# The first chunk of a four-layer kernel: weights and quantised rows turned by DMA instead of TensorE, and new orders on five queues

## The chip, the cores and the metric

The kernel runs on one core of a Trainium2 chip. The metric is the device time of one execution in microseconds (us), the median of several runs. The engines are TensorE (PE: matmuls, and PEld: its weight loads), VectorE (DVE), ScalarE (ACT) and GpSimd (POOL); SyncE (SP) issues nearly all DMAs. Each runs its own list of instructions in order and waits on semaphores.

## The reference

Four layers follow each other on x of shape (64, 32, 512): batch, heads, length. Cut to what matters:

```python
def _L0_cond_ref(u, ..., D, length):            # a state-space convolution
    K = _get_kernel(log_dt, C, log_A_real, A_imag, Lq)
    y = irfft(rfft(u, 2 * Lq) * rfft(K, 2 * Lq)) + u * D[:, None]
    return y * mask                             # mask: position < length of the batch row
def _fake_quant_lastdim(x):
    s = jnp.maximum(jnp.max(jnp.abs(x), -1, keepdims=True) / 127.0, 1e-08)
    return jnp.clip(jnp.round(x / s), -127.0, 127.0) * s
def _L0_ffn_ref(y, gamma, beta, w1, b1, w3, b3):
    h = _layernorm(y, gamma, beta)
    h = einsum('bti,oi->bto', _fake_quant_lastdim(h), _fake_quant_lastdim(w1)) + b1
    h = jax.nn.gelu(h, approximate=False)
    return einsum('bti,oi->bto', _fake_quant_lastdim(h), _fake_quant_lastdim(w3)) + b3

x = x + _L0_ffn_ref(_L0_cond_ref(x, ...), ...)
x = x + _L1_ffn_ref(_L1_cond_ref(x, ...), ...)  # gated experts' LoRA; weight from bit planes
x = x + _L2_ffn_ref(_L2_cond_ref(x, ...), ...)  # per-batch adapters; experts by query and key
x = x + _L3_ffn_ref(_L3_cond_ref(x, ...), ...)  # a 32x32 weight per batch row; LoRA sum
```

The two weights w1 and w3 are 512x512 and are quantised row by row in the kernel, as are the rows of x in layer 0.

## The kernel before

The 2048 rows (32 heads times 64 batch rows) are cut into four chunks of 512 rows (8 heads), each chunk into four row tiles of 128 rows (`NJ` = 4, index j) and the length of 512 into four blocks of 128 (`KD` = 4, index k or o). Chunk c's layers 1 and 2 run together with chunk c + 1's layer 0 in a function `pair`; the pairs follow each other, the middle ones in a loop. Ahead of the first pair stands a prologue, written out by hand for every engine, which makes the shared weights and takes chunk 0 through layer 0. The change is in the prologue.

The work of the prologue, in the order of its dependences:

- SP loads the inputs. DVE and ACT compute the convolution kernels of the first 8 heads (`angles`, `waves`, `factors`, `kernels(0)`, `kernel_skip`), SP writes them to DRAM (`write_kernels`) and reads them back as Toeplitz blocks (`load_toeplitz`, L269 to L274, 128 x 2 x 512 f32, two heads each) into two buffers `toep`. TensorE convolves (`conv`, L1276) row tile j from block j into the PSUM banks `YB[0]` and `YB[1]` in turn. The kernels of the other 24 heads (`rest`) come later in the prologue.
- DVE masks a row tile and takes its statistics (`masked`, L811 to L815), POOL makes the reciprocal deviation (`norms_of`, L364 and L366; it waits first for the rows gamma, beta, b1), DVE normalises and finds the row's scale (`norm`, L825 to L820), ACT rounds by adding a large constant (`t1`, L496), DVE clips and takes the constant off (`clip`, L832).
- The quantised rows have to be turned so that the 512 columns lie on the partitions. In chunk 0 TensorE does it with an identity (`turn1`, four matmuls into the bank `TB`) and ACT evicts the result to `qT` (`dq1`, L534). In chunks 1 to 3 a transposing DMA on SP's queue does it (`turn_rows`, L280).
- TensorE multiplies with the quantised w1 (`g1`), DVE scales (`scaled`, L857), POOL adds b1 (L372, with two gathers by indirect DMA behind each), ACT takes the GELU (L500), DVE finds the new scales (`gelu_max`), ACT rounds (`t2`), DVE clips, the rows are turned again (`turn2`, `dq2`), and TensorE multiplies with w3 (`g2`). DVE adds x (`x1_sum`, L867 and L868), ACT and DVE split the sum in two f16 parts, and the first pair opens with the products by M1 (L1168).
- w1 and w3 are each scaled, rounded (`rounded_weight`, ACT L442), clipped (`clipped_weight`, DVE L791), turned by TensorE (`turned_weight`, L1183, 16 transposes each) and evicted by ACT with the constant taken off (`integer_weight`, L449) to `w1q` and `w3q`.
- Beside this TensorE makes the adapters' rows (`adapters`), the weight from the bit planes (`w2`), and the products `m1` and `bw` (f32, 128x512), which ACT and DVE evict as f16 parts (`m1_hi`, `m1_low`).

The queues' orders are the hand-written lists. DVE's before the rows, and TensorE's around them, are:

```python
weight_scale(0)
angles(rest, T - HC)
clipped_weight(0)
...
weight_scale(1)                     # waits for w3
...
v.wait_ge(ld["rows"], 48)
masked(0, 0), masked(0, 1)

conv(0, 0), conv(0, 1)              # TensorE
weight_scales()
for k in range(2):
    for m in range(KD):
        m1(k, m)
turned_weight(1)
conv(0, 2), conv(0, 3)
```

## Time and profile before

| | |
|---|---|
| median of 3 runs | 453.08 us (452.77 to 455.25) |
| the profiled execution | 455.86 us, its span 454.0 us |
| mean granted clock of TensorE | 0.966 |
| busy in the span | PE 410.5 us, DVE 337.3, ACT 181.0, POOL 84.8 |

The profile covers one execution. Its span runs from the first to the last instruction, and its own time is a little longer than the span. A time in a row is us from the span's start. A row of the timeline tells when a group of instructions started, how long it took, and in brackets how long the engine had been idle before it and what released it. The clock is a share of 2.4 GHz; its lower level, 0.50, is 1.2 GHz.

### The profile page before, as it was taken

How to read it: one execution, taken by the hardware profiler on the slowest of the kernel's cores; microseconds unless marked ns; L12 is line 12 of the kernel's file. 1: busy time of each engine (PE TensorE's matmuls, PEld its weight loads, DVE VectorE, ACT ScalarE, POOL GpSimd, SP SyncE). 2: the span in 40 equal slices, each digit the busy share in tenths (PEclk: the TensorE clock that was granted, in tenths of full speed). 3: DMA queues.
4: the chain of work that ended last, by engine and by line, in shares of the span. 5: the costliest groups of instructions: out<-in, count | busy, mean ns of one | idle time of the engine just before them, and what ended most of it. 6: DMA issues, size and time to landing. Idle time of an engine off the chain costs nothing.

```text
span 454.0 us, 7901 instructions
## 1 busy us (share of the span) xinstructions
PE 410.5 (90%) x3080; PEld 218.5 (48%) x3080; DVE 337.3 (74%) x761; ACT 181.0 (40%) x289; POOL 84.8 (19%) x92
## 2 busy tenths in 40 slices
PE   0469959789997999999999999999999999999995
PEld 0336523346455554545555454645544555344441
DVE  7895496787899967779885959987697944456564
ACT  3756525647226553121665312276231153221111
POOL 0000148100320310012040001125730000033433
PEclk9986976999998999999999999999999999999998
DMA  7966814281101114120012420111330000087762
GB/s 238 421 214 239 239 65 121 64 287 58 56 1 25 25 35 151 47 95 13 15 24 53 155 80 35 24 23 27 82 124 0 1 3 0 2 162 175 150 162 92
DMA packets 48813, 42.94 MB, mean 95 GB/s; under 512 B 32752, under 2 KB 34832, under 8 KB 48144
## 3 DMA queue, kind: packets, MB, share of 16 engines
q1 hardware_dynamic: 47632, 40.18, 30.1%
q0 software_dynamic: 1152, 2.36, 2.0%
q8 instruction: 19, 0.31, 0.3%
q14 instruction: 10, 0.08, 0.1%
HBM read 30.92 MB, written 4.28 MB: 78 GB/s over the span
## 4 chain that ended last, share of the span: by engine, by line
PE 67%; DVE 22%; ACT 5%; issue 4%; DMA 0%; POOLq 0%; POOL 0%; DVEq 0%
PE out L1168 34%; PE row L1168 8%; PE row L1276 7%; PE misc L1168 6%; PE row L1161 4%; PE out L1161 3%; DVE mid L867 2%; DVE mid L868 2%; DVE small L818 1%; ACT mid L515 1%; PE turned L1168 1%; DVE mid L978 1%; DVE row_tiles L826 1%; DVE row_tiles L825 1%; PE out L1183 1%
## 5 line engine op out<-in xcount | busy, mean ns | idle before, releaser
L1168 PE MATMUL out<-mid,M 128*128 128x512 f16 x192 | 44.3, 379 | 1.8 <-DVE mid L887 1.6
L1168 PE MATMUL row<-row_tiles,X 128*128 128x512 f16 x192 | 44.4, 379 | 1.1 <-DVE X L983 1.1
L496 ACT ACTIVATE row_tiles<-row_tiles,cst,small 128x512 f32<-128x512 f32 x32 | 25.9, 809 | 46.1 <-DVE small L820 45.7
L364 POOL TENSOR_TENSOR small<-small,cst 128x1 f32<-128x1 f32 x16 | 7.3, 454 | 193.1 <-DVE small L815 193.1
L1168 PE MATMUL out<-Wqk,mid 128*128 128x512 f16 x192 | 42.9, 379 | 0.4 <-DVE mid L951 0.2
L1168 PE MATMUL out<-mid,Wc 128*128 128x512 f16 x192 | 42.8, 379 | 0.0
L1168 PE MATMUL out<-mid,Wf 128*128 128x512 f16 x192 | 42.7, 379 | 0.0
L400 POOL TENSOR_TENSOR mid<-mid,gamma_row 128x512 f32<-128x512 f32 x16 | 20.3, 1270 | 95.7 <-DVE mid L1147 95.7
L1276 PE MATMUL row<-toeplitz,x_in_chunk 128*64 128x512 f32 (+3 forms) x256 | 37.3, 445 | 0.0
L372 POOL TENSOR_TENSOR row_tiles<-row_tiles,b_row 128x512 f32<-128x512 f32 x16 | 21.0, 1318 | 68.7 <-DVE row_tiles L857 68.6
L1168 PEld LDWEIGHTS row<-row_tiles,X 128*128 128x128 f16 x192 | 18.5, 98 | 24.7 <-DVE X L983 2.1
L1168 PEld LDWEIGHTS out<-mid,M 128*128 128x128 f16 x192 | 17.9, 98 | 25.4 <-DVE mid L887 3.4
L1168 PEld LDWEIGHTS out<-Wqk,mid 128*128 128x128 f16 x192 | 18.6, 98 | 23.4 <-DVE mid L951 1.5
L1168 PEld LDWEIGHTS out<-mid,Wc 128*128 128x128 f16 x192 | 18.3, 98 | 21.8 <-DVE mid L927 0.6
L1168 PEld LDWEIGHTS out<-mid,Wf 128*128 128x128 f16 x192 | 18.6, 98 | 20.8
L1276 PEld LDWEIGHTS row<-toeplitz,x_in_chunk 128*64 128x64 f32 x256 | 17.4, 139 | 21.0 <-issue 18.7
L1139 DVE SCALAR_TENSOR_TENSOR toeplitz<-row,toeplitz 128x512 f16<-128x512 f32 x16 | 11.0, 690 | 20.1 <-ACT toeplitz L649 20.1
L649 ACT ACTIVATE toeplitz<-row 128x512 f16<-128x512 f32 x16 | 9.6, 597 | 40.6 <-PE row L1168 40.6
L1201 PE MATMUL out<-small,M 32*128 32x64 f16 x128 | 7.5, 235 | 18.1 <-ACT M L424 15.4
L818 DVE TENSOR_REDUCE small<-row_tiles 128x1 f32<-128x512 f32 x32 | 21.8, 682 | 1.2 <-ACT row_tiles L500 0.7
L515 ACT ACTIVATE mid<-mid 128x512 f16<-128x512 f32 x16 | 10.1, 630 | 30.6 <-DVE mid L868 30.6
L1161 PE MATMUL row<-w1q,qT 128*128 128x512 bf16 x64 | 18.7, 428 | 2.1 <-ACT qT L534 2.1
(257 smaller groups left out, 771.3 us busy)
## 6 DMA issues: line engine op xcount, KB each, us to landing
toeplitz<-s_kernels SPq DMA_DIRECT2D x16, 512.0 KB, 4.0
x_in_chunk<-xT SPq DMA_DIRECT2D x16, 256.0 KB, 3.5
out<-mid SPq DMA_DIRECT2D x16, 256.0 KB, 2.6
X<-w SPq DMA_DIRECT2D x2, 1024.0 KB, 9.6
mid<-masks_p SPq DMA_DIRECT2D x2, 1024.0 KB, 13.1
mid<-masks_n SPq DMA_DIRECT2D x2, 1024.0 KB, 15.5
Wf<-AsN SPq DMA_DIRECT2D x1, 1024.0 KB, 7.7
X<-Wc SPq DMA_DIRECT2D x1, 1024.0 KB, 8.0
```

The source lines that it names most:

```text
L372: G.tensor_tensor(YM[:, j, :], YM[:, j, :], bb1[:, :], ALU.add).then_inc(sem["v_ready"], 1)
L400: G.tensor_tensor(osb[:, t % 4, :], osb[:, t % 4, :], bb3[:, :], ALU.add).then_inc(sem["rows_biased"], 1)
L496: A(YM[:, j, :], YM[:, j, :], Id, bias=magic, scale=scale[:, j:j + 1]).then_inc(done, 1)
L515: A(xhl[:, 0, o, :], x1T[:, o, :], Cp, scale=SX1).then_inc(sem["x1_hi"], 1)
L649: A(phl[:, t % 2, 0, :], YB[t % 2][:, :], Cp, scale=1.0 / SW).then_inc(sem["p_hi"], 1)
L818: link(V.tensor_reduce(am[:, j:j + 1], YM[:, j, :], AX.X, ALU.max, apply_absolute_value=True))
L867: link(STT(x1T[:, o, :], (YB[0], YB[1], U, TB)[o][:, :], wsc[:, 4 + o:5 + o], SB, Mu, Mu))
L868: STT(x1T[:, o, :], x1T[:, o, :], vec[:, V_B3 + o:V_B3 + o + 1], xTc[:, o, :], A, A).then_inc(sem["x1_ready"], 1)
L1139: STT(phl[:, t % 2, 1, :], YB[t % 2][:, :], 1.0 / SW, phl[:, t % 2, 0, :], Mu, Su).then_inc(sem["p_lo"], 1)
L1161: return P.matmul(o, lhsT, rhs, start=start, stop=stop)
L1168: last = P.matmul(o, lhsT(a), rhs(b), start=start and n == 0, stop=stop and n == NP)
L1276: last = P.matmul(YB[j % 2][64 * s:64 * s + 64, 0:D - 128 * k], xTc[:, k, n:n + B], toep[:, j % 2, s, 128 * k:D], start=k == 0, stop=k == ...
```

## The change

- *Turning.* The weights' integers are made by ACT from the clipped f32 values in SBUF (`wint`, bf16), and four transposing DMAs a weight on SP's queue turn them (`turn_weight`). Chunk 0's rows are clipped by DVE in place, made integers by ACT (`integer_row`), and turned by `turn_rows` as in the other chunks. TensorE's and ACT's part in turning goes; the counts in `turned_rows` move up by one chunk.
- *Toeplitz blocks.* Blocks 2 and 3 of chunk 0 get buffers of their own, laid over `qT` and `w3q`, and all four are issued in a row.
- *SP's order.* w1 goes behind the masks; gamma, beta and b1 behind the Toeplitz blocks; w1's turnings before the small weights; WcT and WqkT, which overwrite w3's and w1's staging buffers, behind all turnings.
- *Orders of ACT, DVE and TensorE.* Below, in the diff. The scale of w3 and the condition index (`cidx`) go from before chunk 0's rows to within and behind them; all four convolutions stand ahead of the M1 products; the w2 evictions stand ahead of w1's rounding.
- Waits: some loads share a semaphore (`small`, `lora`); POOL's wait for the second index goes behind its loop.

```diff
+        first_toep = [toep[:, 0], toep[:, 1]] + [w[:, :, :].rearrange("p k n -> p (k n)").bitcast(fp32).rearrange(
+            "p (s n) -> p s n", s=2) for w in (qT, w3q)]
+        wint = [mid(4 * i, 4, bf16).rearrange("p (o n) -> p o n", o=KD) for i in range(2)]
...
-            return (c - 1) * 64 + (32 * stage + 16 * (j // 2 + 1))
+            return c * 64 + (32 * stage + 16 * (j // 2 + 1))
...
-            sp.dma_start(w1n, w1.rearrange(kp, p=128)).then_inc(ld["w1"], 16)
             for i in range(2):
                 half = slice(16 * i, 16 * i + 16)
                 sp.dma_start(planes[:, 0, half], masks_p[:, half]).then_inc(sem["masks"][i], 16)
                 sp.dma_start(planes[:, 1, half], masks_n[:, half]).then_inc(sem["masks"][i], 16)
-            for i, dst in enumerate((gam, bet, bb1)):
-                sp.dma_start(dst[:, :], rows[i:i + 1, :].to_broadcast([128, D])).then_inc(ld["rows"], 16)
+            sp.dma_start(w1n, w1.rearrange(kp, p=128)).then_inc(ld["w1"], 16)
...
+            def turn_weight(i):
+                for o in range(KD):
+                    sp.wait_ge(sem["wq_int"], 4 * i + o + 1)
+                    sp.dma_start_transpose((w1q, w3q)[i][:, :, 128 * o:128 * o + 128], wint[i][:, o, :]
+                                           ).then_inc(sem["wq_turned"][i], 16)
...
-            load_toeplitz(0, (0, 1), first=True)
+            load_toeplitz(0, range(NJ), first=True)
+            for i, dst in enumerate((gam, bet, bb1)):
+                sp.dma_start(dst[:, :], rows[i:i + 1, :].to_broadcast([128, D])).then_inc(ld["rows"], 16)
             sp.dma_start(wcn, Wc1.rearrange(kp, p=128)).then_inc(ld["wcn"], 16)
             sp.dma_start(w3n, w3.rearrange(kp, p=128)).then_inc(ld["w3"], 16)
-            load_toeplitz(0, (2, 3), first=True)
+            turn_weight(0)
             sp.dma_start(bl1, Bl1.rearrange(kp, p=128)).then_inc(ld["bl1"], 16)
...
+            turn_rows(0, sem["clip1"])
+            turn_rows(0, sem["clip2"], (0, 1))
+            turn_weight(1)
+            turn_rows(0, sem["clip2"], (2, 3))
+            sp.dma_start(stage[1], WcT.rearrange(kp, p=128)).then_inc(ld["wc"], 16)
             sp.dma_start(stage[0], WqkT.rearrange(kp, p=128)).then_inc(ld["wqk"], 16)
...
# ACT
+            def integer_weight(i, outs=range(KD)):
+                for o in outs:
+                    act.wait_ge(sem["wq_clipped"], 4 * i + o + 1)
+                    A(wint[i][:, o, :], (w1n, w3n)[i][:, o, :], Id, bias=nmagic).then_inc(sem["wq_int"], 1)
+            def integer_row(j, slot_free, clipped, done):
+                if slot_free:
+                    act.wait_ge(sem["turned"][j % 2], slot_free)
+                act.wait_ge(clipped, j + 1)
+                A(YQ[:, j % 2, :], YM[:, j, :], Id, bias=nmagic).then_inc(done, 1)
...
+            kernels(0)
+            act.wait_ge(sem["w2_bits"], 1)
+            w2_rows(0), w2_rows(1), w2_rows(2), w2_rows(3)
+            for n in range(8, 12):
+                adapters(n)
+            rounded_weight(0)
+            for n in range(12, 16):
+                adapters(n)
             integer_weight(0)
...
+            t1(0, 0)
+            waves(1, rest)
+            i1(0)
+            act.wait_ge(sem["sw_ps"], 1)
+            A(sw1[:, :], U[:, :], Cp).then_inc(sem["sw_row"], 1)
+            t1(0, 1), i1(1)
             m1_hi(0)
+            t1(0, 2), i1(2)
             t1(0, 3)
+            rounded_weight(1)
+            i1(3)
             m1_hi(1)
+            gelu(0, 0), t2(0, 0), gelu(0, 1), i2(0), t2(0, 1)
+            integer_weight(1, (0, 1))
+            gelu(0, 2)
+            m1_hi(2)
+            i2(1)
+            integer_weight(1, (2, 3))
+            gelu(0, 3), t2(0, 2), i2(2)
+            t2(0, 3)
             act.wait_ge(sem["bw_ps"], 1)
             A(BW[:, 0, :], U[:, :], Cp, scale=SM1).then_inc(sem["bw_hi"], 1)
+            i2(3)
             m1_hi(3)
+            kernels(1), kernels(2)
...
# DVE, from clipped_weight(0) on
+            masked(0, 0), masked(0, 1)
             v.wait_ge(ld["rows"], 48)
+            norm(0, 0)
+            for i in range(KD):
+                step(TS(gx[:, i, :], ident, wsc[:, i:i + 1], None, Mu))
...
+            masked(0, 2), first_clip1(0), norm(0, 1), masked(0, 3), first_clip1(1), norm(0, 2)
+            weight_scale(1)
+            first_clip1(2), norm(0, 3)
+            m1_low(0)
+            scaled(0, 0), first_clip1(3), scaled(0, 1)
             clipped_weight(1)
+            factors(1, rest, T - HC)
+            gelu_max(0, 0), scaled(0, 2), gelu_max(0, 1), first_clip2(0), scaled(0, 3)
             m1_low(1)
+            first_clip2(1), gelu_max(0, 2)
+            first_clip2(2), gelu_max(0, 3)
+            m1_low(2)
+            first_clip2(3)
...
# TensorE, from w2 on
+            for n in range(8, 12):
+                adapters(n)
             pe.wait_ge(sem["k_copied"], 1)
+            conv(0, 0, True), conv(0, 1, True)
+            for n in range(12, 16):
+                adapters(n)
+            conv(0, 2, True), conv(0, 3, True)
             weight_scales()
+            m1(0, 0), m1(0, 1), m1(0, 2), m1(0, 3)
+            g1(0, 0, True)
+            m1(1, 0), m1(1, 1)
+            g1(0, 1, True)
+            m1(1, 2), m1(1, 3)
+            g1(0, 2, True)
+            m1(2, 0), m1(2, 1)
+            g1(0, 3, True)
+            m1(2, 2), m1(2, 3), bw(0), bw(1), bw(2), bw(3), m1(3, 0), m1(3, 1), m1(3, 2), m1(3, 3)
+            kernels(1), kernels(2)
+            row_scales(0)
             pe.wait_ge(sem["sw_row"], 1)
             g2(0, 0, True), g2(0, 1)
```

## Rows read from the trace of the kernel before

**Rows 1.** Busy time by stretches: us, busy us (instructions) by engine, PE clock, DMA share, GB/s.
```profile
60.00:80.00 20.00, 15.23 (x46) 6.06 (x47) 15.32 (x33) 9.31 (x14) 13.80 (x14) 0.66 0.27 78
```

**Rows 2.** Timeline of TensorE to the first pair: start us, us, what, [idle before <-releaser].
```profile
26.68 1.91 PE L1161 MATMUL out<-mid,small 128*32 128x512 fp8e4 x32 [1.76 <-DMA mid<-masks_n]
...
39.02 5.60 PE L1276 MATMUL row<-toeplitz,x_in_chunk 128*64 128x512 f32 x32
...
54.26 4.53 PE L1276 MATMUL row<-toeplitz,x_in_chunk 128*64 128x512 f32 x32
...
62.41 1.89 PE L1161 MATMUL row<-w1q,qT 128*128 128x512 bf16 x4 [0.69 <-ACT qT L534]
...
97.41 7.93 PE L1168 MATMUL out<-mid,M 128*128 128x512 f16 x36 [1.62 <-DVE mid L887]
```

**Rows 3.** Timeline of DVE to the first pair.
```profile
24.92 2.27 DVE L783 TENSOR_REDUCE small<-X 128x4 f32<-128x2048 f32 x1
...
32.88 1.42 DVE L791 TENSOR_SCALAR X<-X 128x512 f32<-128x512 f32 x4
...
40.77 2.29 DVE L783 TENSOR_REDUCE small<-X 128x4 f32<-128x2048 f32 x1 [5.42 <-DMA X<-w]
...
44.02 0.68 DVE L811 TENSOR_TENSOR row_tiles<-row,length_mask 128x512 f32<-128x512 f32 x1
...
56.68 0.69 DVE L811 TENSOR_TENSOR row_tiles<-row,length_mask 128x512 f32<-128x512 f32 x1 [5.63 <-PE row L1276]
...
58.24 0.73 DVE L825 SCALAR_TENSOR_TENSOR row_tiles<-row_tiles,small,gamma_row 128x512 f32<-128x512 f32 x1
...
60.78 0.41 DVE L832 TENSOR_SCALAR row_integers<-row_tiles 128x512 bf16<-128x512 f32 x1
...
66.95 1.63 DVE L826 SCALAR_TENSOR_TENSOR row_tiles<-row_tiles,small,beta_row 128x512 f32<-128x512 f32 x1
...
82.41 1.75 DVE L714 TENSOR_TENSOR Wc<-Wc,Wqk 128x1536 f32<-128x1536 f32 x1
...
85.73 0.68 DVE L818 TENSOR_REDUCE small<-row_tiles 128x1 f32<-128x512 f32 x1
...
86.71 0.43 DVE L832 TENSOR_SCALAR row_integers<-row_tiles 128x512 bf16<-128x512 f32 x1
...
93.67 0.75 DVE L867 SCALAR_TENSOR_TENSOR mid<-row,small,mid 128x512 f32<-128x512 f32 x1 [0.17 <-issue]
```

**Rows 4.** Timeline of the SP queue: start us, us of issuing, what.
```profile
9.80 0.51 SPq L297 DMA_DIRECT2D gamma_row<-rows  x1
...
29.20 0.89 SPq L274 DMA_DIRECT2D toeplitz<-s_kernels  x2
...
398.27 6.76 SPq L342 DMA_TRANSPOSE Wc<-X  x5
```

**Rows 5.** DMA issues by tile: count, KB, median us to landing (gamma: first 30 us).
```profile
toeplitz<-s_kernels SPq DMA_DIRECT2D x16, 512.0 KB, 4.0
...
X<-WqkT SPq DMA_DIRECT2D x1, 1024.0 KB, 8.0
...
qT<-row_integers SPq DMA_TRANSPOSE x24, 2.5
...
gamma_row<-rows SPq DMA_DIRECT2D x1, 256.0 KB, 16.0
```

**Rows 6.** Busy time in stretches of 4 us, columns as in rows 1.
```profile
36.00:40.00 4.00, 4.00 (x19) 3.06 (x19) 0.00 (x0) 3.40 (x6) 0.00 (x0) 0.50 0.99 373
...
140.00:144.00 4.00, 4.00 (x74) 3.61 (x71) 3.42 (x7) 3.90 (x7) 0.00 (x0) 0.57 0.09 19
```

**Rows 7.** Tile qT, 120 to 200 us: ns of one, min/median/max, first and last start.
```profile
L280 SPq DMA_TRANSPOSE qT<-row_integers x8: 1189/1190/1292, 137.1 to 170.0; - x8
```

**Rows 8.** Timeline of ACT: w1's four roundings, then one row's rounding.
```profile
27.64 2.93 ACT L442 ACTIVATE X<-X,cst,small 128x512 f32<-128x512 f32 x4 [5.11 <-DVE small L785]
...
69.73 0.81 ACT L496 ACTIVATE row_tiles<-row_tiles,cst,small 128x512 f32<-128x512 f32 x1 [2.83 <-DVE small L820]
```

More of the change, by code:

```diff
@@ L229, in build @@
         sem["masks"] = [semaphore(f"masks{i}") for i in range(2)]
+        sem["wq_turned"] = [semaphore(f"weight_turned{i}") for i in range(2)]
         sem["turned"] = [semaphore(f"rows_turned{i}") for i in range(2)]
@@ L233, in build @@
         sem["x3_turned"] = [semaphore(f"x3_turned{i}") for i in range(4)]
+        sem["first_toep"] = [semaphore(f"first_toep{j}") for j in range(2)]
         sem["stored"] = [semaphore(f"stored{i}") for i in range(4)]
@@ L240, in build @@
         KB = ((YB[0], 0, 8), (ZB[0], 8, 24), (ZB[1], 24, 32))
-        TURNED = (ZB, (U, ZB[2], ZB[3], TB))
-        ARRIVED = [ld[n] for n in ("wr", "a1", "wc", "wqk", "a2", "wf", "bm")]
+        ARRIVED = [(ld[n], 48 if n == "small" else 16) for n in ("small", "small", "wc", "wqk", "small", "wf", "bm")]
         def x3(s, o, c):
@@ L269, in load_toeplitz, with turn_rows @@
                 for j in pairs:
-                    if not first or j >= 2:
+                    if not first:
                         sp.wait_ge(sem["y_ready"], c * NJ + (j - 1))
                     src = bass.AP(ktoe.tensor, (c * HC + 2 * j) * KPAD, [[1, 128], [KPAD, 2], [1, D]])
-                    sp.dma_start(toep[:, j % 2, :, :], src).then_inc(sem["toep"][j % 2], 16)
-            def turn_rows(c, ready):
-                for j in range(NJ):
+                    if first:
+                        sp.dma_start(first_toep[j], src).then_inc(sem["toep" if j < 2 else "first_toep"][j % 2], 16)
+                    else:
+                        sp.dma_start(toep[:, j % 2, :, :], src).then_inc(sem["toep"][j % 2], 16)
+            def turn_rows(c, ready, tiles=range(NJ)):
+                for j in tiles:
                     sp.wait_ge(ready, c * NJ + (j + 1))
@@ L827, in norm @@
                 scales(j, s1, rs1, sem["rs1_ready"])
-            def clip(c, j, ready, done):
-                v.wait_ge(ready, c * NJ + (j + 1))
-                TS(YQ[:, j % 2, :], YM[:, j, :], MAGIC - QMAX, MAGIC, ALU.max, Su).then_inc(done, 1)
             def clip_both(c, j, ready, done):
@@ L1253, in _ @@
                 w2(i)
-            for n in range(8, 16):
-                adapters(n)
-            turned_weight(0)
             def weight_scales():
@@ L1263, in weight_scales, with conv @@
                 last.then_inc(sem["sw_ps"], 1)
-            def conv(c, j):
-                pe.wait_ge(sem["toep"][j % 2], c * 32 + (16 * (j // 2) + 16))
+            def conv(c, j, first=False):
+                if first:
+                    pe.wait_ge(sem["toep" if j < 2 else "first_toep"][j % 2], 16)
+                else:
+                    pe.wait_ge(sem["toep"][j % 2], c * 32 + 16 * (j // 2))
                 if j >= 2:
@@ L1276, in conv @@
                         last = P.matmul(YB[j % 2][64 * s:64 * s + 64, 0:D - 128 * k], xTc[:, k, n:n + B],
-                                        toep[:, j % 2, s, 128 * k:D], start=k == 0, stop=k == KD - 1)
+                                        (first_toep[j] if first else toep[:, j % 2])[:, s, 128 * k:D], start=k == 0, stop=k == KD - 1)
                 last.then_inc(sem["y_ready"], 1)
-            def turn(c, j, bank, ready, drained, free, done):
-                pe.wait_ge(ready, c * NJ + (j + 1))
-                if free:
-                    pe.wait_ge(drained, c * NJ + free)
-                for k in range(KD):
-                    last = mm(bank[:, 128 * k:128 * k + 128], YQ[:, j % 2, 128 * k:128 * k + 128], idb[:, :], True, True)
-                last.then_inc(done, 1)
-            def turn1(c, j):
-                turn(c, j, TB, sem["clip1"], sem["q1_drained"], j, sem["q1_tr"])
-            def turn2(c, j):
-                if j == 1:
-                    pe.wait_ge(sem["g1_scaled"], c * NJ + NJ)
-                turn(c, j, (TB, YB[1])[j % 2], sem["clip2"], sem["q2_drained"], max(j - 1, 0), sem["q2_tr"])
             def g1(c, j, first=False):
-                if first:
-                    pe.wait_ge(sem["q1_drained"], j + 1)
-                else:
-                    pe.wait_ge(sem["turned"][j % 2], turned_rows(c, 0, j))
+                if first and j == 0:
+                    pe.wait_ge(sem["wq_turned"][0], 64)
+                pe.wait_ge(sem["turned"][j % 2], turned_rows(c, 0, j))
                 if j < 2:
@@ L1319, in g2 @@
             def g2(c, o, first=False):
-                if o == 0 and not first:
+                if first:
+                    pe.wait_ge(sem["wq_turned"][1], 64)
+                if o == 0:
                     pe.wait_ge(sem["g1_scaled"], c * NJ + NJ)
```

163 lines of the change are left out of this document (37 added, 126 removed).

## The prediction

> **What bounds the kernel now.** I read the page first, then busy time by stretches, then the timelines of TensorE, DVE, ACT and the SP queue up to the opening of the first pair, because every edit lies ahead of it except waits that keep their meaning. Shortly before it no engine is full: from 60 to 80 PE is busy 15.2 of 20 us, DVE 15.3, ACT 9.3, and PE's mean clock is 0.66 [rows 1]. The opening itself is the first M1 matmul, at 97.41 [rows 2]. So the prologue is a chain of handovers, and its length, not an engine's load, is what an order can change. On DVE the reader is to see two long stalls, 5.42 us until w3 has landed and 5.63 us until the third convolution [rows 3]. Chunk 0's rows begin at 44.02, and 53.4 us later the pair opens. I forecast when these rows begin and how long that chain is now.
>
> **The change, part by part.**
>
> *Loads and the start of the rows.* w1 now goes out behind the four mask loads, and the three broadcast rows behind the Toeplitz blocks. The same five megabytes lead the queue, so the last of them lands when the last mask did: TensorE waited for it until 26.68 [rows 2]. I take 26.7 for w1. The ends are 24.92, when DVE comes free for it, and 29.20, when the SP queue got past everything ahead of the first Toeplitz issue [rows 3, 4]. From there DVE needs w1's scale and the angles, 32.88 - 24.92 = 8.0, and four clips, 1.4 [rows 3]: 26.7 + 9.4 = 36.1. The scale of w3 with its stall and the condition index no longer stand ahead of the rows, so these could begin 7.9 us before 44.02.
>
> *Four Toeplitz blocks at once.* The kernels' write no longer lies behind the rows; I issue the first block at 26.8 instead of 29.20, and 4.0 us later [rows 5] it is there: 30.8. Blocks three and four get buffers of their own, which by itself I cost at nothing, since TensorE reached them only behind eight f32 products and w3's turning; that they now come earlier in its order takes the 5.63 us stall away. Two convolutions take 4.53 us at the full clock (2.4 GHz) and took 5.60 as the clock came back [rows 2]. From 36 to 40 TensorE stood at 0.50 (1.2 GHz) although it was busy 4.00 of 4 us [rows 6]; short waits lay before that stretch, 1.76 us for the masks among them [rows 2]. The new order leaves it waiting for the first block, so I take half clock: 4.5 us each, done at 35.3 and 39.9. DVE's first row tile takes 58.24 - 56.68 = 1.6 [rows 3] and then waits 2.2 us; at full clock that wait is nothing. Both ends stay in the range.
>
> *gamma, beta and b1* must land before the first norm, on DVE and on POOL. They were queued before anything else was left to wait for; now 2 MB of Toeplitz blocks stand ahead of them. Those 2.75 MB take 7.4 us from 26.8 at the 373 GB/s of [rows 6] and 11 us at two thirds of it, and some 2 us to land: 36 to 40. Masked(0, 1) ends at 41.5, so I cost this at nothing; uncovered, each us late is a us.
>
> *Row tiles.* From 39.9 DVE runs masked(0, 1) 1.6, four norms of 60.78 - 58.24 = 2.5, two more masked tiles 3.1, three clips 1.1, w3's scale 2.6 (2.29 and its two small companions) and four diagonal products, which I put at 1.1, under the 1.4 of four tiles four times as wide [rows 3]: 19.7 us, with handovers 60.0. The transposing DMAs of w1 and of rows 0 to 2 lie beside this: SP holds each for 1.19 us and it lands 2.5 us after its issue [rows 5, 7], and DVE first reads a g1 result after norm(0, 3). The sixteen groups of turnings on TensorE and their sixteen evictions by ACT go. In their place ACT gets sixteen passes from SBUF to bf16. I cost such a pass at 0.7, near 2.93 / 4 and below a row's rounding, 0.81 [rows 8]; the trace has no such form, 0.6 to 0.8 is possible and moves the sum by half a us.
>
> *From the last scale to the last turning.* Here ACT and DVE alternate, and ACT's in-order queue has w3's rounding ahead of row 3's integers and of the first GELU. From 60.0: round 0.8, four weight roundings 2.9, last weight clip 0.4, factors 85.73 - 82.41 = 3.3, scales of the first GELU row 86.71 - 85.73 = 1.0 [rows 3, 8], at 68.4. Then round 0.8, GELU 0.7, scales 1.0, clip 0.4, integers 0.7, round 0.8, two weight passes 1.4, GELU 0.7, M1 eviction 0.6, integers of row 1 0.7: 76.2. What waits behind: SP turns row 1, then w3's four blocks, then rows 2 and 3, in that order. The last turning is issued after six others, 76.2 + 6 x 1.19 = 83.4, and lands at 85.9. Its integers come from ACT at about 82.6, so SP decides, by 0.8.
>
> *To the pair.* g2(0, 0) needs that landing. TensorE has had little to do by then, so I cost it at half clock, as the four-matmul group at 62.41 did: 1.9 [rows 2], 87.8. From DVE's first sum to the pair it is 97.41 - 93.67 = 3.7 [rows 2, 3]: 91.6. Chunk 0's bias adds on POOL still meet DVE: one second norm step took 1.63 [rows 3], about 0.9 more than its neighbours. That could strike the factors three times (2.6) or not more than before (0); I add 0.5: 92.1. WcT and WqkT are now issued only at 84.6, behind the turnings. Such a load lands in 8.0 us [rows 5], so by 93.1; ACT reads them behind chunk 0's four x1 conversions, the last of which comes well after the opening. That hides them; without that cover it is 1 us. From the opening on all is as before.
>
> Sum: 97.4 - 92.1 = 5.3 us. The profiled execution took 455.86 us, its span 454.0 and 1.9 around it; it lies 2.8 above the median of the runs. Against its own time the sum gives 450.6, against the median 453.08 it gives 447.8.
>
> **The rivals.**
>
> *The clock stays up.* The two convolutions then end at 35.3 (2.2 less) and g2(0, 0) takes 1.0 (0.9 less): opening at 89.0, 444.7. For it: TensorE has w2 and adapters nearly up to the first block. Against: from 140 to 144 TensorE was as busy, and the clock was 0.57 there too [rows 6].
>
> *The gain is eaten at the seam.* TensorE's M1, Bl1 and kernel products are done near 74, and up to 86 it has only the row scales. If the low clock lasts some 10 us there (it stood all through 36 to 40 and came back only in the convolutions that took 5.60), it reaches from 86 to 96; the first pair's 36 products of 7.93 us [rows 2] then lose 4.4 / 2 = 2.2, and if POOL strikes the factors at the full 2.6 as well, 4.3 of the 5.3 are gone: 452.1. Against: 0.57 over 140 to 144 means only some 3.4 us at half clock.
>
> *gamma, beta and b1 come late.* If the blocks move at half the rate of [rows 6], the rows land at 43 or later, POOL's two steps follow, and the first norm starts near 44 instead of 41.5: 450.3. For it: they are behind four blocks. Against: gamma, issued at 9.80 behind all masks, was there 16.0 us later, at 25.8 [rows 4, 5], 0.9 before the last mask. The Trainium skill (DMA: Bandwidth & Descriptors, Queues, rings and completion order) says that each DMA engine takes its descriptors in ring order. By it the rows get nothing until the blocks have been read, an estimate of 450.3 if these are slow and 447.8 if not. The trace agrees only roughly: gamma overtook by 0.9 us.
>
> *The turnings run one after another: slower.* Eight turnings of rows and eight of weights stand in SP's in-order queue. The 24 of the other chunks were spread out, each waiting for a clip, so their 1.19 us was seen without a neighbour in flight. If each had to land before the next starts, six pitches at the end cost 2.5 instead of 1.19: 7.9 more, opening at 100.0, 455.7. It decides from 2.5 us a turning (5.3 + 2.3 to lose over six). Against: at 398.27 five turnings of wider tiles left in 6.76 us, 1.35 each [rows 4].
>
> **How the numbers follow.** What a measurement of this kernel can tell from no change is about 0.5%, 2.3 us. My forecast, 447.8, has 0.46, with 445.8 to 450.5 as its own range (w1 1.8 earlier or 2.5 later, no collision or all). The clock staying up has 0.14, the seam 0.16, late rows 0.07, slow turnings 0.15, and 0.02 is for what I have not seen. Faster: 0.46 + 0.14 + 0.03 of the late rows + 0.01 = 0.64. Within 0.5%: 0.16 + 0.04 + 0.01 = 0.21. Slower: 0.15. The range holds all but the slow turnings, 444.5 to 453.5.
>
> **What would show it.** Right: masked(0, 0) near 36 and no DVE wait for w3; the second convolution's end near 40 at 0.50; the last row's rounding just before w3's roundings, near 60; seven turnings issued back to back at 1.2 us, the last ending near 84.6; the first M1 matmul near 92. Wrong: rows landing after 41; a turning that lands more than 3 us after its issue; ACT passes far from 0.7; DVE waiting several us for w1, or for a GELU; ACT waiting for WcT after the opening; an opening pair that has grown.

## The result and the profile after

The kernel after takes 448.71 us in the median of 4 runs (448.13 to 449.60), the kernel before in the same comparison 452.92 (452.62 to 455.25): a ratio of 0.989, 95% interval [0.9852, 0.9927]. The forecast was 447.8.

The profiled execution of after took 449.24 us, its span 447.4. The first pair opens at 91.10 instead of 97.41 [rows 2], 6.3 us earlier; what follows takes 356.3 us where it took 454.0 - 97.41 = 356.6. So 6.3 of the 6.6 us between the two spans lie ahead of the opening. The profiled executions differ by 6.6 us and the medians by 4.2, because that of before lay 2.9 above its median and that of after 0.5: executions of the kernel before fall either between 451.8 and 453.1, at a mean granted clock of 0.979 to 0.983, or between 454.8 and 456.0, at 0.966 to 0.970, and the profiled one is of the latter.

TensorE's timeline of after (start, time taken, line, operation, tiles; in brackets the idle time before and what ended it):

```profile
31.62 6.22 PE L1277 MATMUL row<-toeplitz,x_in_chunk 128*64 128x512 f32 x32 [3.14 <-issue]
...
38.70 2.37 PE L1277 MATMUL row<-qT,x_in_chunk 128*64 128x512 f32 x16
40.91 2.32 PE L1277 MATMUL row<-w3q,x_in_chunk 128*64 128x512 f32 x16
...
78.57 1.16 PE L1179 MATMUL turned<-cst,small 128*128 128x128 f32 x8 [3.04 <-DVE small L834]
85.10 3.57 PE L1179 MATMUL row<-qT,w3q 128*128 128x512 bf16 x8 [5.37 <-DMA qT<-row_integers]
88.46 1.91 PE L1179 MATMUL misc<-qT,w3q 128*128 128x512 bf16 x4
...
91.10 7.93 PE L1186 MATMUL out<-mid,M 128*128 128x512 f16 x36
```

The first two convolutions take 6.22 us together and all four are done by 43.2; the fourth of them came at 58.8 before [rows 2]. The last long wait of the prologue is the 5.37 us before 85.10, and a transposing DMA ends it. Four stretches of it by granted clock (stretch; length, PE busy and its instructions; clock; DMA share; GB/s):

```profile
32.00:36.00 4.00, 4.00 (x20) 0.57 1.03 375
36.00:40.00 4.00, 4.00 (x56) 1.00 1.06 389
...
84.00:88.00 4.00, 2.90 (x7) 0.50 0.76 230
88.00:92.00 4.00, 4.00 (x15) 0.71 1.05 389
```

SP's queue, DVE, and POOL's bias adds:

```profile
48.45 27.40 SPq L286 DMA_TRANSPOSE qT<-row_integers  x6
75.89 5.22 SPq L310 DMA_TRANSPOSE w3q<-mid  x4
81.16 2.58 SPq L286 DMA_TRANSPOSE qT<-row_integers  x2
```

```profile
27.20 2.29 DVE L808 TENSOR_REDUCE small<-X 128x4 f32<-128x2048 f32 x1 [2.21 <-DMA X<-w]
...
36.51 0.69 DVE L825 TENSOR_TENSOR row_tiles<-row,length_mask 128x512 f32<-128x512 f32 x1
...
38.06 0.66 DVE L825 TENSOR_TENSOR row_tiles<-row,length_mask 128x512 f32<-128x512 f32 x1
...
39.61 0.75 DVE L839 SCALAR_TENSOR_TENSOR row_tiles<-row_tiles,small,gamma_row 128x512 f32<-128x512 f32 x1
...
43.06 0.69 DVE L825 TENSOR_TENSOR row_tiles<-row,length_mask 128x512 f32<-128x512 f32 x1
...
61.62 1.74 DVE L739 TENSOR_TENSOR Wc<-Wc,Wqk 128x1536 f32<-128x1536 f32 x1
...
63.87 2.03 DVE L741 TENSOR_TENSOR BG<-Wc,mid 128x384 f32<-128x384 f32 x1
...
66.41 0.68 DVE L832 TENSOR_REDUCE small<-row_tiles 128x1 f32<-128x512 f32 x1
...
71.82 1.62 DVE L860 TENSOR_SCALAR row_tiles<-row_tiles 128x512 f32<-128x512 f32 x1 [0.29 <-ACT row_tiles L509]
...
87.08 0.75 DVE L880 SCALAR_TENSOR_TENSOR mid<-row,small,mid 128x512 f32<-128x512 f32 x1 [3.02 <-PE row L1179]
```

```profile
64.20 1.27 POOL L386 TENSOR_TENSOR row_tiles<-row_tiles,b_row 128x512 f32<-128x512 f32 x1
...
71.86 1.28 POOL L386 TENSOR_TENSOR row_tiles<-row_tiles,b_row 128x512 f32<-128x512 f32 x1
```

Both stalls of [rows 3], for w3 and for the third convolution, are gone: the four row tiles follow each other from 36.51. From 75.89 to 83.74 SP turns w3 and rows 2 and 3 without a pause, six turnings, 1.31 us from start to start (7.85 / 6), behind row 1's. That is the queue which the prediction took to be the one that decides.

### The profile page after: what moved, and what is told of

The parts are those of the page before. It is cut to its first block, busy times and chain, and to the rows that moved or that the text cites. A ratio compares the mean times of both kernels' runs of the same rounds, so it can differ in the third digit from the quotient of the medians.

```text
span 447.4 us, 7776 instructions
## 1 busy us (share of the span) xinstructions
PE 399.5 (89%) x3016; PEld 210.2 (47%) x3016; DVE 339.4 (76%) x760; ACT 182.1 (41%) x289; POOL 85.3 (19%) x92
## 4 chain that ended last, share of the span: by engine, by line
PE 53%; DVE 26%; ACT 7%; DMA 5%; issue 4%; SPq 3%; POOL 1%; POOLq 0%; DVEq 0%; ACTq 0%
PE out L1186 29%; PE row L1186 8%; PE misc L1186 5%; PE row L1277 5%; DMA X<-w 4%; PE row L1179 3%; DVE mid L881 2%; DVE mid L880 2%; DVE small L832 2%; DVE row_tiles L840 2%; DVE row_tiles L839 1%; ACT mid L528 1%; PE turned L1186 1%; DVE small L827 1%; DVE mid L991 1%
## 5 line engine op out<-in xcount | busy, mean ns | idle before, releaser
L1277 PE MATMUL row<-toeplitz,x_in_chunk 128*64 128x512 f32 (+3 forms) x224 | 33.4, 454 | 3.1 <-issue 3.1
L1157 DVE SCALAR_TENSOR_TENSOR toeplitz<-row,toeplitz 128x512 f16<-128x512 f32 x16 | 11.1, 692 | 20.1 <-ACT toeplitz L674 20.1
L1277 PEld LDWEIGHTS row<-toeplitz,x_in_chunk 128*64 128x64 f32 x224 | 16.2, 143 | 21.3 <-issue 19.1
L528 ACT ACTIVATE mid<-mid 128x512 f16<-128x512 f32 x16 | 10.1, 630 | 34.7 <-DVE mid L881 34.7
L1179 PE MATMUL row<-w1q,qT 128*128 128x512 bf16 x64 | 16.6, 390 | 7.4 <-DMA qT<-row_integers 7.0
L543 ACT ACTIVATE mid<-mid 128x512 f16<-128x512 f32 x16 | 10.0, 630 | 23.2 <-DVE mid L944 23.2
```

The costliest lines, as they stand in the source:

```text
L528: A(xhl[:, 0, o, :], x1T[:, o, :], Cp, scale=SX1).then_inc(sem["x1_hi"], 1)
L543: A(xhl[:, 0, o, :], x1T[:, o, :], Cp).then_inc(sem["x2_hi"], 1)
L1157: STT(phl[:, t % 2, 1, :], YB[t % 2][:, :], 1.0 / SW, phl[:, t % 2, 0, :], Mu, Su).then_inc(sem["p_lo"], 1)
L1179: return P.matmul(o, lhsT, rhs, start=start, stop=stop)
L1277: last = P.matmul(YB[j % 2][64 * s:64 * s + 64, 0:D - 128 * k], xTc[:, k, n:n + B], (first_toep[j] if first else toep[:, j % 2])[:, s, 128 ...
```

## The experiments

Each ran beside executions of the kernel before on the same chip. "Opening" is the first M1 matmul of the profiled execution. The median of the kernel before moved from 452.86 to 454.92 between the comparisons, so variants are set against each other by their own times, their ratios with intervals, and the steps in their traces.

| run | median us | ratio to before, 95% | opening |
|---|---|---|---|
| after | 448.71 | 0.989 [0.9852, 0.9927] | 91.10 |
| again (before, one execution) | 454.87 | | 96.42 |
| orders_only | 452.35 | 0.9969 [0.9935, 1.0003] | 93.53 |
| orders_blocks | 452.48 | 0.9958 [0.9923, 0.9992] | 96.23 |
| te_turn | 453.26 | 0.9984 [0.9956, 1.0012] | 94.96 |
| two_blocks | 453.98 | 0.9999 [0.9970, 1.0027] | 95.02 |
| double_turn | 453.92 | 1.0012 [0.9987, 1.0036] | 94.96 |
| warm | 452.17 | 0.9948 [0.9921, 0.9975] | 96.02 |
| early_w3 | 445.23 | 0.9823 [0.9766, 0.9880] | 87.02 |
| late_factors | 445.73 | 0.9851 [0.9812, 0.9891] | 87.28 |
| late_both | 448.45 | 0.9897 [0.9865, 0.9928] | 90.54 |
| late_gathers | 446.83 | 0.9828 [0.9774, 0.9882] | 88.72 |
| best | 443.52 | 0.977 [0.9733, 0.9807] | 85.33 |

**again**: the kernel before, unchanged.

> The kernel before, unchanged. Its first profiled execution took 455.86 us, 2.9 above the median of its runs, while the changed kernel's took 449.24, 0.5 above its median; so the two traces differ by 6.6 us and the medians by 4.2. Theory: the extra 2.4 us of the first profile lie in the prologue, where TensorE's clock stood at 0.50 from 64 to 72; a second execution nearer the median opens the first pair at 94.5 to 95.5 and has 356.6 us from there on. Rival: the opening is at 97.4 again, and what differs between executions lies behind it.

It took 454.87 us with the opening at 96.42: 0.99 less than the first profile in both. What differs between these two executions therefore lies in the prologue. Both took more than the median, so the opening of an execution near it was not seen, and the theory on it stays untested.

**orders_only**: of the change only the orders on TensorE, ACT, DVE and POOL; SP's queue, the two buffers and TensorE's turnings stay, and DVE still takes w3's scale and clips ahead of the third tile.

```diff
 conv(0, 0), conv(0, 1)                      # TensorE
+adapters(12), ..., adapters(15)
+turned_weight(0)
 weight_scales()
-m1(0, 0), ..., m1(1, 3)
-turned_weight(1)
 conv(0, 2), conv(0, 3)
+m1(0, 0), ..., m1(1, 3)
+turned_weight(1)
...
-weight_scale(1)                             # DVE, ahead of the rows
 masked(0, 0), masked(0, 1)
 v.wait_ge(ld["rows"], 48)
+norm(0, 0)
+weight_scale(1)
 clipped_weight(1)
```

> The kernel before with the new orders alone, as far as they go without the turning DMAs: the first two convolutions ahead of w1's turning, chunk 0's first norm ahead of w3's scale, the w2 evictions ahead of w1's rounding, the condition index late. TensorE still turns the weights and rows. Theory (the time came from the rows starting earlier, the chain behind them keeps its length of about 53.5 us): masked(0, 0) at 36 to 38 and the opening at 90 to 92, so 447 to 449 us. Rival (the turning DMAs shorten or loosen the chain, the orders alone do not): the opening at 95 or later, 451 to 453 us.

The rows begin at 37.10 instead of 44.02 [rows 3], and still only 0.3% came of it, with an interval that reaches 1. My theory that the orders were the gain fell: the third tile is masked at 50.61, since DVE works on w3 before it, and from the first row to the opening (93.53) it takes 56.4 us instead of 53.4.

**two_blocks**: the kernel after, but blocks three and four go into the two old buffers, issued behind w3's load once the first tiles are masked.

```diff
-load_toeplitz(0, range(NJ), first=True)
+load_toeplitz(0, (0, 1), first=True)
 ... rows, Wc1
 sp.dma_start(w3n, w3.rearrange(kp, p=128)).then_inc(ld["w3"], 16)
+load_toeplitz(0, (2, 3), first=True)        # each waits for its buffer
 turn_weight(0)
```

> The changed kernel with blocks 2 and 3 loaded into the two old buffers again, after w3's load is issued and after the convolution that frees each. Theory (a buffer of its own is worth nothing, as the prediction costs it): within 0.5 us of the changed kernel, 448.7. Rival (the blocks now stand behind Wc1 and w3 in a queue that was busy until 47 in the changed kernel, so the third convolution starts at 44 to 46 instead of 38.7, and DVE, which wants it at 43.06, waits): 451 to 452 us.

The whole gain is gone: 453.98 us is 5.3 above after, and more than the rival's 451 to 452. The third convolution on TensorE's timeline of two_blocks, and the third tile on DVE's:

```profile
30.93 6.19 PE L1272 MATMUL row<-toeplitz,x_in_chunk 128*64 128x512 f32 x32 [3.12 <-issue]
...
42.54 7.21 PE L1272 MATMUL row<-toeplitz,x_in_chunk 128*64 128x512 f32 x32 [4.47 <-DMA toeplitz<-s_kernels]
```

```profile
47.12 0.69 DVE L823 TENSOR_TENSOR row_tiles<-row,length_mask 128x512 f32<-128x512 f32 x1 [4.84 <-PE row L1272]
```

The convolution starts at 42.54 behind a wait for the block, where after has its third at 38.70. DVE waits 4.84 us for it and masks the third tile at 47.12 instead of 43.06. From there to the opening it takes 47.90 us, in after 48.04, so the wait for this block is the whole loss that the trace shows, 3.9 us at the opening.

**early_w3**: the kernel after; ACT makes w3's integers right behind the first GELU, and SP turns them ahead of rows 0 to 3 of the second layer.

```diff
-gelu(0, 0), t2(0, 0), gelu(0, 1), i2(0), t2(0, 1)
-integer_weight(1, (0, 1))
+gelu(0, 0)
+integer_weight(1)
+t2(0, 0), gelu(0, 1), i2(0), t2(0, 1)
 gelu(0, 2), m1_hi(2), i2(1)
-integer_weight(1, (2, 3))
...
-turn_rows(0, sem["clip2"], (0, 1))          # SP
 turn_weight(1)
-turn_rows(0, sem["clip2"], (2, 3))
+turn_rows(0, sem["clip2"])
```

> The changed kernel with w3's four integer passes on ACT ahead of the first rounding of the second stage, where ACT waited 3.4 us for DVE, and with w3's four turnings ahead of those of the GELU rows on SP's queue. Theory (the seven turnings at the end of SP's queue, 1.3 us each, set the opening; without w3's four in front the last row's turning waits only for its own integers): last turning issued at about 79.5 instead of 82.45, opening at 87.5 to 88.5, 445.5 to 446.5 us. Rival (DVE and ACT set it, the queue only looks like it): last turning within 1 us of 82.45 and 448 to 449 us.

The same work on every engine, the opening 4.1 us earlier, the median 3.5. SP's queue in it, and on ACT the rounding and the integers of row 3 (they are the last of the first and of the second layer):

```profile
64.07 5.85 SPq L310 DMA_TRANSPOSE w3q<-mid  x4
70.42 9.13 SPq L286 DMA_TRANSPOSE qT<-row_integers  x4
```

```profile
56.76 0.81 ACT L508 ACTIVATE row_tiles<-row_tiles,cst,small 128x512 f32<-128x512 f32 x1 [1.77 <-DVE small L833]
...
77.62 0.72 ACT L548 ACTIVATE row_integers<-row_tiles,cst 128x512 bf16<-128x512 f32 x1
```

The four rows' turnings now take 9.13 us, with pauses: SP waits for integers again, and ACT and DVE decide. Not all of the 4.1 us is SP's, because the edit moves four passes on ACT too. 0.7 us was there at the rounding of row 3, ahead of all that was moved (56.76, in after 57.48). Row 3's integers were ready at 78.34 instead of 80.82, a further 1.8 us: w3's passes no longer stand between the rows' on ACT, and of ACT's wait of 3.36 us for DVE ahead of the second rounding 0.93 is left. The 1.6 us that remain are what SP held row 3 for in after, from 80.82 to its issue near 82.5.

**double_turn**: the kernel after; each turning of w3 is issued twice.

```diff
 sp.dma_start_transpose((w1q, w3q)[i][:, :, 128 * o:128 * o + 128], wint[i][:, o, :]).then_inc(...)
+if i == 1:
+    sp.dma_start_transpose(spare[o], wint[i][:, o, :]).then_inc(...)
...
-pe.wait_ge(sem["wq_turned"][1], 64)
+pe.wait_ge(sem["wq_turned"][1], 128)
```

> The kernel after; each of w3's four turnings is issued twice, the second time into memory that nobody reads, and TensorE waits for all eight. Theory (SP's in-order queue sets the opening, and turnings of one size pass at one pitch of 1.30 us): four pitches later, 5.2 us, 453.9 us, the opening at 96.3, the seven turnings a row of eleven at 1.30 each. Rival 1 (they run beside each other and only the last one's landing counts): 449 us, the opening unchanged. Rival 2 (more turnings in flight land later each): more than 6.5 us, over 455 us, with a pitch above 1.5.

453.92 us, 5.2 above after, as the theory had it to a tenth. The opening is at 94.96 and not at the theory's 96.3 because the rows began 1.3 us earlier in this execution (35.19 against 36.51); from there the chain is 59.77 against 54.59 us, 5.2 longer. SP's queue in it:

```profile
74.56 1.29 SPq L310 DMA_TRANSPOSE w3q<-mid  x1
75.88 1.27 SPq L313 DMA_TRANSPOSE mid<-mid  x1
...
83.75 1.27 SPq L313 DMA_TRANSPOSE mid<-mid  x1
85.06 2.58 SPq L286 DMA_TRANSPOSE qT<-row_integers  x2
```

Ten turnings, 1.31 us from start to start.

**orders_blocks**: orders_only with the two blocks' own buffers.

```diff
-load_toeplitz(0, (0, 1), first=True)
+load_toeplitz(0, range(NJ), first=True)
...
-load_toeplitz(0, (2, 3), first=True)
```

> The kernel before with the new orders and with buffers of their own for Toeplitz blocks three and four; TensorE still turns the weights and rows and ACT still evicts them. It differs from the kernel after in the turnings alone. Theory (the turnings by DMA carry part of the gain, because they take sixteen products, sixteen evictions and their handovers out of the chain): slower than the kernel after by 1.5 to 4 us, 450 to 452.5 us, the opening 1.5 to 4 us later than its 91.1. Rival (orders and own buffers are the whole gain, and SP's pitch of 1.30 us eats what the DMA saves): the orders alone measured 452.35 and the own buffers were worth 5.3 us when they were taken out of the kernel after, so 447 us, the opening between 88 and 90, level with the kernel after or ahead of it. Third tile masked at 43 instead of 50.6 by both.

452.48 us against 452.35 for orders_only: with this order on DVE the buffers give nothing. Both forecasts of the third tile at 43 missed: it is masked at 51.05, again behind w3's clips, so block three's arrival did not matter. The time fits the theory, but since DVE's order differs as well, the run does not yet tell what the turnings are worth.

**te_turn**: orders_blocks with DVE's list as in after (w3 behind the rows). TensorE turns w1 behind the four convolutions, each row just before its g1 or between M1's products, and w3 behind the last g1. Its list, against that of after:

```diff
 conv(0, 2), conv(0, 3)                      # TensorE
+turned_weight(0)
 weight_scales()
 m1(0, 0), ..., m1(0, 3)
+turn1(0, 0)
 g1(0, 0)
...
+turn1(0, 3)
 g1(0, 3)
+turned_weight(1)
 m1(2, 0), m1(2, 1)
+turn2(0, 0)
 m1(2, 2), m1(2, 3), bw(0), bw(1)
+turn2(0, 1)
...
```

> All of the change's orders and the blocks' own buffers, DVE's list with w3 behind the rows included, but TensorE turns the weights and rows as before and ACT evicts them. Against the kernel after it differs in the turnings alone. Theory (orders and buffers together are the gain; turning by DMA saves nothing at the opening, because it puts a landing of 2.5 us and a pitch of 1.30 us where TensorE and ACT need about 1.9 us a row): 445.5 to 449.5 us, the opening between 88 and 91.5. Rival (the sixteen products with their evictions and handovers are what the DMA takes out of the chain): 450 to 453 us, the opening later than 92.5.

The time and the opening are the rival's (450 to 453 us, later than 92.5). The third tile is masked at 43.86, near after's 43.06, and still the kernel gains nothing. ACT's, DVE's and TensorE's timelines in te_turn:

```profile
44.81 2.42 ACT L455 ACTIVATE w1q<-out,cst 128x512 bf16<-128x512 f32 x4 [3.58 <-PE out L1197]
...
60.87 0.81 ACT L500 ACTIVATE row_tiles<-row_tiles,cst,small 128x512 f32<-128x512 f32 x1 [4.19 <-DVE small L822]
...
77.67 0.60 ACT L538 ACTIVATE qT<-turned 128x512 bf16<-128x512 f32 x1 [1.34 <-PE turned L1175]
```

```profile
47.96 0.43 DVE L834 TENSOR_SCALAR row_integers<-row_tiles 128x512 bf16<-128x512 f32 x1 [2.46 <-ACT row_tiles L500]
```

```profile
74.00 3.41 PE L1175 MATMUL out<-X 128*128 128x512 f32 x4 [3.47 <-ACT w3q L455]
```

Most of the loss comes early. ACT waits 3.58 us for w1's turnings, which TensorE reaches only behind the fourth convolution, evicts them, and only then rounds row 0, at 47.10 instead of 42.58. So DVE waits 2.46 us before row 0's clip, and row 3 is rounded at 60.87 instead of 57.48: 3.4 of the 3.9 us by which the pair opens later are lost there. Behind it TensorE waits 3.47 us until ACT has evicted w3 and the banks are free, and two evictions of rows wait 1.34 us each for turnings that stand behind a pair of f32 products; but from row 3's rounding to the opening it takes 34.09 us, in after 33.62, so these waits hardly lengthen the chain. It is one order of several that could be written: one with w1's turnings ahead of the third convolution, as orders_only has them, was not tried with this list on DVE, and how much of the 4.6 us by which te_turn's median lies above after's is the turning itself is not shown.

**late_factors**: early_w3, and DVE's four steps of `factors` for the other 24 heads behind the second row's clip.

```diff
-factors(1, rest, T - HC)
 gelu_max(0, 0), scaled(0, 2), gelu_max(0, 1), first_clip2(0), scaled(0, 3)
 m1_low(1)
-first_clip2(1), gelu_max(0, 2)
+first_clip2(1)
+factors(1, rest, T - HC)
+gelu_max(0, 2)
```

> The variant with w3 turned early; the kernel factors of the other 24 heads (four DVE steps, 4.8 us) move on DVE from before the first GELU's scales to behind the second row's clip. Theory (DVE's list holds the first GELU's scales back, 65.7 instead of 63.4, and all that follows is that chain): the opening 1.5 to 3 us earlier than that variant's 87.0, 442 to 443.7 us. Rival (POOL's in-order list decides: two gathers hold the second row's bias from 60 to 64 and two more the third's until 67.5, so the later rows can come no earlier; and the factors then stand in the way of the last rows): 445 us, the opening within 0.7 of 87.0.

The opening at 87.28 is the rival's. The factors met no bias add at their new place (3.3 us, 70.61 to 73.92), but there the third row's scales waited for them.

**late_both** and **late_gathers**: POOL's eight gathers behind all four bias adds, in late_factors and in early_w3.

```diff
 for j in range(NJ):
     bias_of(0, j)
+for j in range(NJ):
     for g in (2 * j, 2 * j + 1):
         pl.indirect_dma_start(bgs[:, g], None, Bs, ...)
```

> As the one before, and POOL's eight gathers stand behind all four bias adds. Theory (with the gathers out of the way ACT's own work is the limit, about 12 us from the first GELU's end at 63.4 to the last integers): last integers near 75.5 instead of 78.3, the opening 84 to 85, 442 us. Rival 1 (DVE's factors alone held the chain): no better than the one before by more than 0.4. Rival 2 (the gathers, now last on POOL, meet later DVE work or come late for their reader in the first pair): the opening earlier but the time after it longer than 356.3 us.

late_both was 3.2 us slower than early_w3, its opening 3.5 us later, although its last integers were ready at 78.86, 0.5 behind. No theory had that; the last turning came late, and late_gathers was made for it.

> The variant with w3 turned early, and POOL's eight gathers behind all four bias adds; nothing else. Theory (gathers and transposing DMAs share the DMA engines: the run with both moves had its gathers issued from 69.9 to 80.3, and its last turning, issued at 78.9, landed at 84.6 instead of some 2.5 us after its issue): the last turning lands 4 us or more after its issue, the opening 89 to 91, 447 to 449.5 us. Rival (the place of the factors did that): the opening at 87.0 or earlier, 445 us.

SP's queue, POOL and TensorE in late_gathers:

```profile
70.68 8.33 SPq L286 DMA_TRANSPOSE qT<-row_integers  x4
```

```profile
71.83 1.14 POOL L400 DMA_INDIRECT mid<-Bs,small  x1 [0.17 <-issue]
...
80.78 0.95 POOL L400 DMA_INDIRECT mid<-Bs,small  x1 [0.30 <-issue]
```

```profile
83.14 3.19 PE L1179 MATMUL row<-qT,w3q 128*128 128x512 bf16 x7 [5.15 <-DMA qT<-row_integers]
```

SP has issued its last turning by 79.01, earlier than early_w3 (79.55), but TensorE gets it at 83.14, 4.13 us later, where early_w3's came 1.36 and after's 1.36 us behind the end of the issue (80.91 - 79.55 and 85.10 - 83.74); in late_both it was 4.51. So gathers in flight delay the turnings. The trace of after shows it too, where it costs nothing: row 1's turning, issued at 74.66 just behind POOL's last gather (74.58), landed 5.4 us later, w3's four 4.6 to 2.5 us after their issue, and row 3's 2.6. The opening is 1.7 us later than in early_w3, just short of the 89 to 91 expected (0.7 of it was there at row 3's rounding, 57.49 against 56.76), and the times (444.44 to 448.92) do not tell the two kernels apart.

**warm**: the kernel after with fifteen f32 products that nobody reads, from the kernels' products to the first g2.

```diff
 kernels(1), kernels(2)
+for n in range(6):
+    mm(TB[:, :], ident, lmask[:, :], True, True)
 row_scales(0)
+pe.wait_ge(sem["m1_lo"], 3)                # until the bank ZB[2] is free
+for n in range(9):
+    mm(ZB[2][:, :], ident, lmask[:, :], True, True)
 g2(0, 0, True), g2(0, 1)
```

> The kernel after with fifteen more f32 products of 128x512 on TensorE, whose results nobody reads: six ahead of the row scales and nine behind them, so that TensorE is busy while it would wait for the last turning. Theory (the group that ends the wait runs at half clock, 1.9 us instead of 1.0, because TensorE had been idle): granted clock from 84 to 92 at 1.0 instead of 0.50 to 0.71, the first group 1.0 us, the opening 0.9 us earlier, 447.8 us. Rival 1 (the clock is low there for another reason): clock and opening as they were, 448.7. Rival 2 (the products run at half clock themselves and end after 85.1): the opening later by up to 3 us.

I had mis-sized the products: such a product is two instructions, 0.9 us, so the fifteen ended at 91.3, 6.2 us after the point at which after could start. As a time the run is lost. Its trace still answers the question of the clock. Stretches and TensorE's timeline of warm:

```profile
84.00:88.00 4.00, 4.00 (x11) 1.00 0.68 227
88.00:92.00 4.00, 3.95 (x11) 1.00 1.04 369
```

```profile
83.42 7.89 PE L1179 MATMUL out<-length_mask,cst 128*128 128x512 f32 x18
91.36 1.67 PE L1179 MATMUL row<-qT,w3q 128*128 128x512 bf16 x7
...
96.02 7.93 PE L1186 MATMUL out<-mid,M 128*128 128x512 f16 x36 [1.26 <-DVE mid L900]
```

With TensorE busy the clock stays at 1.00, and from the start of the first g2 to DVE's first sum it takes 92.29 - 91.36 = 0.93 us, where after took 87.08 - 85.10 = 1.98. The half clock behind the wait costs 1.05 us there, and 1.3 up to the opening (4.66 us from the first g2 in warm, 6.00 in after). The filler itself cost more than it gave; only best, below, has a part of this back, with a shorter wait.

**best**: early_w3, with the gathers ahead of the biases and the factors in DVE's waits.

```diff
 norms_of(0): ...                            # POOL, behind the deviation of row j
+    for g in ((), (0, 1), (2, 3), (4, 5, 6, 7))[j]:
+        pl.indirect_dma_start(bgs[:, g], ...)
...
-factors(1, rest, T - HC)                    # DVE
+factors_first(1, rest)                      # its first step
 gelu_max(0, 0), scaled(0, 2)
+factors_rest(rest, T - HC)                  # the other three
 gelu_max(0, 1), first_clip2(0), scaled(0, 3)
```

> The variant with w3 turned early; the gathers stand on POOL between and behind the four reciprocal deviations, ahead of the biases, and of the four steps of the kernel factors one stands ahead of the first GELU's scales and three ahead of the second's, where DVE waits for ACT. Theory (gathers out of the turnings' way, biases that wait for no gather, factors in DVE's waits): last integers of row 3 near 76, last turning landed by 79, the opening 84.5 to 85.5, 442 to 443.5 us. Rival 1 (the gathers now hold up w1's and the first rows' turnings, which TensorE needs at 51): the first scaled row later than 58, the opening no earlier than 87, 445 us. Rival 2 (the last rows are held by ACT's own list): the opening at 86 to 87, 444.5.

443.52 us, the fastest: the opening at 85.33 is in the theory's range, the median 0.02 above it. Two of its steps were off: row 3's integers are ready at 77.63 instead of 76 and the last turning lands at 80.41 instead of by 79. Behind the shorter wait (2.49 us) the granted clock was 0.78 from 80 to 82, where after had 0.50 from 84 to 88; that made up for them, and no theory had it, so the hit is in part luck:

```profile
80.41 2.50 PE L1184 MATMUL row<-qT,w3q 128*128 128x512 bf16 x7 [2.49 <-DMA qT<-row_integers]
82.70 1.91 PE L1184 MATMUL misc<-qT,w3q 128*128 128x512 bf16 x4
...
85.33 7.93 PE L1191 MATMUL out<-mid,M 128*128 128x512 f16 x36
```

From the first g2 to the third it takes 82.70 - 80.41 = 2.29 us, in after 88.46 - 85.10 = 3.36.

## Why the prediction was right

Its sum came out at an opening of 92.1; measured 91.10. (Its terms to the pair add up to 91.5 where it writes 91.6. Its range of 445.8 to 450.5 does not follow from the ends it names, which with the sum's 0.5 for collisions give 445.5 to 452.4; 448.71 lies in both.) The mechanism was the forecast one: the rows begin 7.5 us earlier, the two stalls on DVE are gone, and SP's queue ends the chain. By its own steps:

- *Start of the rows*: w1 was there for DVE at 27.20 (forecast 26.7), the first tile at 36.51 (36.1). Right, 0.4 late.
- *Four blocks, half clock*: mis-sized. I took half clock for both convolutions, 9.0 us; they took 6.22, because the clock was 0.57 only up to 36 and 1.00 after. DVE did not wait the 2.2 us for the second tile: 38.06 instead of 39.9. With the later start that term was 2.2 too long. The third and fourth convolution took the 5.63 us stall away as said. "Which by itself I cost at nothing" holds: orders_blocks shows no gain from the buffers beside orders_only; but in the new orders taking them away costs all of it, 5.3 us (two_blocks).
- *gamma, beta and b1*: landed at 38.3, inside 36 to 40; the norm at 39.61 did not wait. Hidden, as costed.
- *Row tiles*: from the second tile to row 3's rounding 19.4 us (57.48 - 38.06) for a forecast of 20.1. ACT's passes from SBUF took 0.64 to 0.72 for 0.7.

```profile
57.48 0.81 ACT L509 ACTIVATE row_tiles<-row_tiles,cst,small 128x512 f32<-128x512 f32 x1 [1.78 <-DVE small L834]
58.20 2.92 ACT L457 ACTIVATE X<-X,cst,small 128x512 f32<-128x512 f32 x4
...
73.92 0.71 ACT L549 ACTIVATE row_integers<-row_tiles,cst 128x512 bf16<-128x512 f32 x1
...
80.10 0.72 ACT L549 ACTIVATE row_integers<-row_tiles,cst 128x512 bf16<-128x512 f32 x1 [0.25 <-DMA qT<-row_integers]
```

- *From the last scale to the last turning*: the factors took 4.8 us (61.62 to 66.41) instead of 3.3. One step of 0.56 took 2.03 while POOL added a bias; a clip of 0.43 took 1.62 beside another. I had added 0.5 for such collisions and it was 1.5 in the factors alone. The integers of row 1 were ready at 74.63 (76.2), 1.6 early after the earlier start, and the turnings took 1.31 instead of 1.19 each. The last was issued near 82.4 (83.4). That SP decides is shown, not only read: double_turn adds four pitches and 5.2 us. I had SP deciding by 0.8; row 3's integers were ready at 80.82, so it was 1.6, and early_w3 has these 1.6 us back, with more from ACT's list.
- *To the pair*: the first g2 at half clock, 1.98 for 1.9; from DVE's first sum to the opening 4.0 for 3.7. After the opening nothing changed, 356.3 for 356.6; WcT, issued at 83.79, hides as said: ACT reads it at 95.00 without a wait.

The misses cancel in part. Row 3's rounding came 2.5 us early (57.48 for 60.0), most of it from the convolutions, 2.2 too long in the sum; the collisions and the pitch, 1.0 and 0.7 too short, took about 1.7 of it back until the last landing (85.10 for 85.9). That they have opposite signs is luck. In the traces the opening moved by 6.3 us for a forecast of 5.3, and against the medians the gain was 4.2; with before's median at 452.92 instead of 453.08 that is the 0.9 by which 447.8 was low. The sum was made against an execution 2.8 above the median and then taken off the median, which no step of it argues; no profile of before near its median was had, so which term is smaller there stays open.

The rivals: the turnings do not run one after another (pitch 1.31, while row 1's landed 5.4 us after its issue and w3's 4.6 to 2.5). By the prediction's own sign, a landing of more than 3 us, it would have been wrong here, and it was not: these landings overlap, and only the last one, 2.6, is waited for. The rows were not late; the clock came back for the convolutions, not at the seam, but there the opening pair did not grow (7.93 us for its 36 products, as in [rows 2]).

What I had wrong behind the prediction was the share of the parts. Orders, buffers and turnings by DMA give nothing measurable in orders_only and te_turn, 0.4% in orders_blocks and nothing in two_blocks; only all three together give 1.1%. For the buffers two_blocks shows why: the third tile's wait comes back. For the turnings it is not shown, since te_turn lost most of its time by where w1's turnings stood, and turning by DMA without the new orders was not run.

## What to carry to other kernels

When work is moved from an engine to a DMA queue, add up that queue's back-to-back pitch at the place where the result is waited for, and put first what is ready first: here making and turning w3 ahead of the second layer's rows was worth 3.5 us, nearly as much as the whole change, about half of it on SP's queue and half in ACT's list. Test the parts of a change together as well as alone, since each can be worth nothing until the next wait is gone. Before moving small work out of the way (gathers, factors), look at what it will run beside at its new place.

## What the runs showed of the hardware

- Transposing DMAs of 128x512 bf16 within SBUF leave SP's queue every 1.30 to 1.31 us back to back, and the last of them reached TensorE 1.4 us after its issue had ended in after and early_w3, with no gather in flight. With POOL's gathers in flight that became 4.1 and 4.5 us (late_gathers, late_both). The Trainium skill (DMA: Bandwidth & Descriptors, Queues, rings and completion order) says that each DMA engine goes round between the queues that have work for it, packet by packet; the delay agrees with that.
- A DVE step with two inputs from SBUF took 2.03 us instead of 0.56 beside a bias add on POOL. The Trainium skill (GPSIMD Engine Reference, Specifications) says that GpSimd's way into SBUF is shared with VectorE and contended by VectorE's instructions with two SBUF inputs or in a 2-port perf mode; the trace agrees for the two inputs. A clip, which has one input, went from 0.43 to 1.62 us beside another bias add; whether it ran in such a mode no run here shows.
